# Cross-attention scores in four matmuls on row quarters, with the order of a group and the PSUM banks dealt anew

**Profiler page.** The page is one execution under the profiler, slowest core; times in us unless marked ns, Lnnn a source line. Parts: engine busy times, 40 slices in busy tenths (PEclk is TensorE's granted clock), DMA queues, the critical chain, the costliest instruction groups (busy, mean ns, idle before and its releaser), DMA issues.

```text
span 1078.5 us, 27678 instructions
## 1 busy us (share of the span) xinstructions
PE 982.9 (91%) x8834; PEld 672.0 (62%) x8834; DVE 717.1 (66%) x2414; ACT 473.8 (44%) x1382; POOL 450.2 (42%) x1655
## 2 busy tenths in 40 slices
PE   5589999999999999999999998899999997999992
PEld 2236666666666666666666666566666665665551
DVE  6478888888888888888888854556565654422224
ACT  1173555555555555555555521444444442302221
POOL 0001777777777777777777730111111130201113
PEclk9799999999999999999999999999999998799996
DMA  5002400000000000000000005000000015000112
GB/s 145 0 1 92 119 0 0 0 0 0 0 0 0 0 0 0 0 0 0 0 0 0 0 2 235 21 23 23 22 21 21 0 59 234 26 23 30 39 39 83
DMA packets 15911, 34.00 MB, mean 32 GB/s; under 512 B 6944, under 2 KB 10912, under 8 KB 14688
## 3 DMA queue, kind: packets, MB, share of 16 engines
q1 hardware_dynamic: 13760, 28.04, 7.7%
q0 software_dynamic: 2112, 5.51, 1.7%
HBM read 29.87 MB, written 5.51 MB: 33 GB/s over the span
## 4 chain that ended last, share of the span: by engine, by line
PE 84%; DVE 6%; issue 4%; ACT 3%; DMA 2%; POOL 1%; POOLq 0%; SPq 0%; DVEq 0%; ACTq 0%
PE bank L516 9%; PE spread_banks L621 8%; PE spread_banks L556 5%; PE bank L578 4%; PE bank L605 4%; PE bank L593 4%; PE spread_banks L521 4%; PE bank L548 4%; PE bank L565 4%; PE bank L570 4%; PE spread_banks L792 3%; DVE gram_w L1004 3%; PE spread_banks L759 2%; PE bank L817 2%; PE bank L506 2%
## 5 line engine op out<-in xcount | busy, mean ns | idle before, releaser
L1090 DVE TENSOR_REDUCE arena<-spread_banks 112x1 f32<-112x375 f32 x128 | 70.0, 547 | 79.3 <-PE spread_banks L621 78.5
L1544 POOL TENSOR_TENSOR arena<-tables,small 128x448 f32<-128x448 f32 x32 | 29.8, 933 | 218.5 <-PE spread_banks L621 177.2
L621 PE MATMUL spread_banks<-tables,arena 128*112 128x375 f32 x256 | 104.6, 492 | 9.3 <-ACT arena L1374 7.1
L1374 ACT ACTIVATE arena<-spread_banks,arena 112x375 f32<-112x375 f32 x128 | 73.0, 578 | 61.0 <-DVE arena L1090 60.8
L1342 ACT ACTIVATE q_now<-q_one,cols 128x16 f32<-128x16 f32 x112 | 34.4, 307 | 131.1 <-DVE q_one L1027 131.1
L516 PE MATMUL bank<-m_b,p_bd 128*128 128x128 f32 (+1 forms) x338 | 89.6, 347 | 1.1 <-POOL p_bd L1525 1.1
L516 PE MATMUL bank<-outer,p_bd 128*128 128x128 f32 x336 | 88.4, 345 | 0.0
L1317 ACT COPY s_b<-bank 128x512 f32<-128x512 f32 x113 | 66.1, 585 | 23.0 <-PE bank L516 16.3
L1525 POOL TENSOR_TENSOR p_bd<-q_now,mask_b 128x128 f32<-128x128 f32 x112 | 45.5, 406 | 57.1 <-ACT q_now L1342 56.7
L1476 POOL COPY now<-tables 128x53 f32 (+1 forms) x113 | 25.9, 229 | 101.2 <-DVE tables L964 96.9
L578 PE MATMUL bank<-gram_w,k_bd 128*128 128x64 f32 x224 | 45.5, 285 | 16.0
(11 more groups left out here) (275 smaller groups left out, 2540.3 us busy)
## 6 DMA issues: line engine op xcount, KB each, us to landing
tables<-in_w_r SPq DMA_DIRECT2D x8, 1536.0 KB, 11.0
arena<-in_ctx_t SPq DMA_DIRECT2D x8, 375.0 KB, 3.2
rows_dram<-in_c_zero SPq DMA_DIRECT2D x1, 1792.0 KB, 8.3
arena<-rows_dram POOLq DMA_DIRECT2D x14, 128.0 KB, 2.3
out_dram<-w_out POOLq DMA_DIRECT2D x14, 128.0 KB, 2.0
arena<-in_w_shared SPq DMA_DIRECT2D x1, 1536.0 KB, 6.7
mask_i<-in_mask SPq DMA_DIRECT2D x8, 187.5 KB, 3.5
arena<-in_xt SPq DMA_DIRECT2D x1, 896.0 KB, 4.9
```

Of the source, the lines that this page charges most:

```text
L621: mm(bank[hh % 3][0:L, 0:S2], q_bd[g % 2][:, h, :], k_t[par][:, g, :], start=True, stop=True).then_inc(sc_ready, 1)
L1090: v.tensor_reduce(row_max[g % 2][0:L, h:h + 1], bank[hh % 3][0:L, 0:S2], AX.X, ALU.max, negate=True).then_inc(max_ready, 1)
L1374: a(prob[h][0:L, :], bank[hh % 3][0:L, 0:S2], ACT.Exp, bias=row_max[g % 2][0:L, h:h + 1]).then_inc(exp_ready, 1)
```

**Old kernel.**

| what | value |
| --- | --- |
| median of 3 runs | 1080.17 us (1079.27 to 1080.49) |
| profiled execution: its own time, its span | 1080.06 us, 1078.5 us |
| granted TensorE clock, whole span | 0.971 |
| attention loop, 678.4 to 893.2 us of the span | 214.8 us |
| busy in the loop: TensorE, VectorE, ScalarE, GpSimd | 206.8, 129.7, 94.9, 33.2 us |
| granted TensorE clock in the loop | 1.00 |
| exponential, L1374, mean of one (128 of them) | 578 ns |
| mask work, L1069, L1071, L1073, mean of one each | 345, 355, 474 ns |

**Computes.**

```python
def _L0_xattn_ref(query, key, value, mask, Wq, bq, Wk, bk, Wv, bv, Wo, bo):
    B, L, D, H = (4, 512, 256, 16); DK = D // H
    nb = query.shape[0]
    def proj(x, W, b):
        return (x @ W.T + b).reshape(nb, -1, H, DK).transpose(0, 2, 1, 3)
    q = proj(query, Wq, bq)
    k = proj(key, Wk, bk)
    v = proj(value, Wv, bv)
    score = jnp.einsum('bhqd,bhkd->bhqk', q, k) / jnp.sqrt(DK)
    score = jnp.where(mask[:, None, :, :] == 0, -1000000000.0, score)
    p = jax.nn.softmax(score, axis=-1)
    x = jnp.einsum('bhqk,bhkd->bhqd', p, v)
    return x.transpose(0, 2, 1, 3).reshape(nb, -1, H * DK) @ Wo.T + bo
```

**Modification.** TensorE computes the four scores of a group in a row, each over the 32 rows of its own head, into four banks of their own (0 to 3), once all exponentials of the group before are done. The transposes of probabilities move to banks 4 and 5, the values to bank 6, and the key projection, the value projection and the turned outputs share bank 7. The order within a group is changed on TensorE, VectorE and ScalarE accordingly.

```diff
@@ -611,22 +611,21 @@
                               start=(m == 0), stop=(m == MC - 1))
                 last.then_inc(vp_ready, 1)
 
-            def score(b, par, g, h):
-
-                hh = 4 * g + h
-                if h == 0:
-                    pe.wait_ge(qbd_ready, LEAD + b * 4 + (g + 1))
-                    pe.wait_ge(kp_moved, LEAD + b * 4 + (g + 1))
-                pe.wait_ge(exp_ready, LEAD + b * H + max(hh - 2, 0))
-                mm(bank[hh % 3][0:L, 0:S2], q_bd[g % 2][:, h, :], k_t[par][:, g, :],
-                   start=True, stop=True).then_inc(sc_ready, 1)
+            def scores(b, par, g):
+
+                pe.wait_ge(qbd_ready, LEAD + b * 4 + (g + 1))
+                pe.wait_ge(kp_moved, LEAD + b * 4 + (g + 1))
+                pe.wait_ge(exp_ready, LEAD + b * H + 4 * g)
+                for h in range(4):
+                    mm(bank[h][0:L, 0:S2], q_bd[g % 2][32 * h:32 * h + 32, h, :], k_t[par][32 * h:32 * h + 32, g, :],
+                       start=True, stop=True).then_inc(sc_ready, 1)
 
             def turn_probs(b, g, h):
 
                 pe.wait_ge(exp_ready, LEAD + b * H + (4 * g + h + 1))
                 pe.wait_ge(pt_moved if h % 2 == 0 else pt_copied, LEAD + b * 8 + (2 * g + h // 2))
                 for k in range(KC):
-                    last = nc.tensor.transpose(bank[3 + h % 2][0:KW, k * L:(k + 1) * L],
+                    last = nc.tensor.transpose(bank[4 + h % 2][0:KW, k * L:(k + 1) * L],
                                                prob[h][0:L, k * KW:(k + 1) * KW], ident[0:L, 0:L])
                 last.then_inc(pt_ready, 1)
 
@@ -639,7 +638,7 @@
                     pe.wait_ge(o_copied, LEAD + b)
                 for k in range(KC):
                     for h in range(4):
-                        last = mm(bank[5][32 * h:32 * h + 32, g * L:(g + 1) * L], v_t[par][0:KW, k, 4 * g + h, :],
+                        last = mm(bank[6][32 * h:32 * h + 32, g * L:(g + 1) * L], v_t[par][0:KW, k, 4 * g + h, :],
                                   prob_t[g % 2][0:KW, k, h * L:(h + 1) * L], start=(k == 0), stop=(k == KC - 1),
                                   skip_group_check=True)
                 last.then_inc(pv_ready, 1)
@@ -655,28 +654,36 @@
 
                 nxt = b + 1
                 for g in range(4):
-                    for h in range(4):
-                        if g < 3:
-                            score(b, par, g + 1, h)
-                        elif not last:
-                            score(nxt, 1 - par, 0, h)
-                        turn_probs(b, g, h)
-                        if h == 0 and not last:
-                            pe.wait_ge(kp_moved, LEAD + nxt * 4 + g)
-                            if g == 0:
-                                pe.wait_ge(ctx_in[1 - par], loads * 32)
-                            k_project(nxt, 1 - par, g, bank[6])
-                        if h == 0 and g == 1 and not first:
+                    if g < 3:
+                        scores(b, par, g + 1)
+                    elif not last:
+                        scores(nxt, 1 - par, 0)
+                    turn_probs(b, g, 0)
+                    turn_probs(b, g, 1)
+                    if g == 0 and not first:
+                        values(b - 1, 1 - par, 3)
+                    if not last:
+                        if g == 0:
+                            pe.wait_ge(ctx_in[1 - par], loads * 32)
                             pe.wait_ge(vp_moved, LEAD + b * KC + KC)
-                            turn_values(b - 1)
-                        if h == 1 and g > 0:
-                            values(b, par, g - 1)
-                        elif h == 1 and not first:
-                            values(b - 1, 1 - par, 3)
-                        if h == 2 and g > 0 and not last:
+                        elif g == 1:
                             pe.wait_ge(att_ready, LEAD + b)
+                        else:
                             pe.wait_ge(vp_moved, LEAD + nxt * KC + (g - 1))
+                        k_project(nxt, 1 - par, g, bank[7])
+                    turn_probs(b, g, 2)
+                    turn_probs(b, g, 3)
+                    if g > 0:
+                        values(b, par, g - 1)
+                        if not last:
+                            pe.wait_ge(kp_moved, LEAD + nxt * 4 + (g + 1))
                             v_project(nxt, 1 - par, g - 1, bank[7])
+                    elif not first:
+                        if last:
+                            pe.wait_ge(vp_moved, LEAD + b * KC + KC)
+                        else:
+                            pe.wait_ge(kp_moved, LEAD + nxt * 4 + 1)
+                        turn_values(b - 1)
 
 
             pe.wait_ge(yt_ready, L // PAIR + 1)
@@ -719,14 +726,14 @@
             pe.wait_ge(q_moved, 4)
             pe.wait_ge(q_copied, 4)
             pe.wait_ge(cleared, 2)
-            for h in range(4):
-                score(0, 0, 0, h)
+            scores(0, 0, 0)
             batch(0, 0, 1, first=True)
             with pe.Fori(0, B // 2 - 1) as i:
                 batch(i * 2 + 1, 1, i + 2)
                 batch(i * 2 + 2, 0, i + 2)
             batch(B - 1, 1, None, last=True)
             values(B - 1, 1, 3)
+            pe.wait_ge(att_ready, LEAD + B - 1)
             turn_values(B - 1)
 
             pe.wait_ge(att_ready, LEAD + B)
@@ -1087,7 +1094,7 @@
             def maximum(b, g, h):
                 hh = 4 * g + h
                 dve.wait_ge(sc_ready, LEAD + b * H + (hh + 1))
-                v.tensor_reduce(row_max[g % 2][0:L, h:h + 1], bank[hh % 3][0:L, 0:S2], AX.X,
+                v.tensor_reduce(row_max[g % 2][0:L, h:h + 1], bank[h][0:L, 0:S2], AX.X,
                                 ALU.max, negate=True).then_inc(max_ready, 1)
 
             def move_probs(b, g, h):
@@ -1095,7 +1102,7 @@
                 dve.wait_ge(pt_ready, LEAD + b * H + (4 * g + h + 1))
                 dve.wait_ge(pv_ready, LEAD + b * 4 + (g - 1))
                 v.tensor_copy(prob_t[g % 2][0:KW, :, h * L:(h + 1) * L],
-                              bank[3 + h % 2][0:KW, 0:KC * L].rearrange("p (k q) -> p k q", k=KC)).then_inc(pt_moved, 1)
+                              bank[4 + h % 2][0:KW, 0:KC * L].rearrange("p (k q) -> p k q", k=KC)).then_inc(pt_moved, 1)
 
             def divide(b):
                 dve.wait_ge(ot_ready, LEAD + b + 1)
@@ -1108,21 +1115,22 @@
             def batch(b, par, loads, first=False, last=False):
                 nxt = b + 1
                 for g in range(4):
+                    if g == 0 and not last:
+                        prepare_mask(nxt, 1 - par, loads)
+                    if g == 1 and not first:
+                        divide(b - 1)
                     for h in range(4):
-                        if h == 3 and g > 0 and not last:
-                            move_v(nxt, 1 - par, g - 1, bank[7])
                         if g < 3:
                             maximum(b, g + 1, h)
                         elif not last:
                             maximum(nxt, 0, h)
-                        if h % 2 == 0:
-                            move_probs(b, g, h)
-                        if h == 1 and not last:
-                            if g == 0:
-                                prepare_mask(nxt, 1 - par, loads)
-                            move_k(nxt, 1 - par, g, bank[6])
-                        if h == 1 and g == 1 and not first:
-                            divide(b - 1)
+                        if h == 0:
+                            move_probs(b, g, 0)
+                    if not last:
+                        move_k(nxt, 1 - par, g, bank[7])
+                    move_probs(b, g, 2)
+                    if g > 0 and not last:
+                        move_v(nxt, 1 - par, g - 1, bank[7])
 
 
             dve.wait_ge(now_ready, L + 1)
@@ -1364,32 +1372,33 @@
             def copy_values(b):
                 act.wait_ge(pv_ready, LEAD + b * 4 + 4)
                 act.wait_ge(ot_ready, LEAD + b)
-                nc.scalar.copy(o_raw.rearrange("p g q -> p (g q)"), bank[5][:, 0:4 * L]).then_inc(o_copied, 1)
+                nc.scalar.copy(o_raw.rearrange("p g q -> p (g q)"), bank[6][:, 0:4 * L]).then_inc(o_copied, 1)
 
             def exponent(b, g, h, fresh=False):
                 hh = 4 * g + h
                 act.wait_ge(max_ready, LEAD + b * H + (hh + 1))
                 if not fresh:
                     act.wait_ge(pt_ready, LEAD + b * H + (hh - 3))
-                a(prob[h][0:L, :], bank[hh % 3][0:L, 0:S2], ACT.Exp, bias=row_max[g % 2][0:L, h:h + 1]).then_inc(exp_ready, 1)
+                a(prob[h][0:L, :], bank[h][0:L, 0:S2], ACT.Exp, bias=row_max[g % 2][0:L, h:h + 1]).then_inc(exp_ready, 1)
 
             def copy_probs(b, g, h):
                 act.wait_ge(pt_ready, LEAD + b * H + (4 * g + h + 1))
                 act.wait_ge(pv_ready, LEAD + b * 4 + (g - 1))
                 nc.scalar.copy(prob_t[g % 2][0:KW, :, h * L:(h + 1) * L],
```

(11 more changed lines are left out.)

**Effect.** New time over old: 0.9574, so faster.

The kernel after takes 1033.62 us (median of four runs, 1033.13 to 1034.19) where the kernel before takes 1079.72 (1078.44 to 1080.49): a ratio of 0.9574, 95% interval 0.9558 to 0.9591. The profiled execution has a span of 1031.5 us at a mean granted clock of 0.968.

A forecast was written before the change was run, and what follows sets the result against it. TensorE's summed work was taken to bound the cross-attention stage: start 3.5 us, seven batches 142 and the last 16.5 make 162 in place of 214.8. Some 50 us fall away, giving 1030 us, range 1022 to 1044.

The forecast's parts named there:

- Four scores take 0.8 us: Cross-attention scores on row quarters: two rounds of passes take 0.63 us, plus about half of 0.43 for unhidden weights.
- The array then has 19.4 us of work a batch: TensorE's summed work per cross-attention batch after the change: about 19.4 us, with four scores at 0.8 us.
- a batch is 20.3 us: Cross-attention batch after the change: TensorE limits at 4.9 us a group, except the mask group at about 5.3.
- The group with the mask work grows to about 5.3 us: Cross-attention group with 1.2 us of VectorE mask work: the one group TensorE does not limit, about 5.3 us.
- A batch was about 26.3 us before: Cross-attention before the change: TensorE's scores, probability turns, projections, values and turned values sum to about 26.3 us a batch.
- The start takes 3.5 us, seven batches 142, the last 16.5: Cross-attention stage after the change: start 3.5 us, seven batches 142, and a last batch bound by the chain, 16.5.
- 162 us in place of 214.8: Whole cross-attention stage: 162 us after the change against 214.8 before; some 50 us fall away, allowing for unplanned waits.
- The barrier's chain is 4.1 us, below TensorE's own 4.9: Next scores wait for four exponentials: 0.95 us, four maxima and a copy at about 0.48, exponential 0.58; TensorE's group 4.9.
- Strongest way to the other side: Scores run serially: 2.52 us stay, barrier and mask group add about 0.8 a batch; 1086 us, chance of slower 0.03.

**Why the prediction was right, and where its terms were off.**

The forecast was 1030 us in a range of 1022 to 1044, faster by some 50 us, because four scores on row quarters would run at once and take 0.8 us in place of 2.52. Measured were 1033.62 us, 46.1 us faster, and the main cause is the one forecast: the four scores of a group take 0.83 us on the chain of waits where they took 2.52. With the row quarters alone undone, and order, barrier and banks kept, the kernel took 1074.5 us. So about 41 of the 46 us belong to the row quarters. The order and the banks by themselves are worth about 4, of which the attention stage shows 1.2 and the unchanged stages behind it 2.9.

- **"Four scores take 0.8 us."** Measured 0.83 us, with four passes under way at once, against 2.52 for four over 128 rows: a factor of 3.04. The Trainium skill, in TensorE: Matmul & The Clock Gate (Part 3: Packing small matmuls), gives 3.07 for four row tiles with 512 columns; this case's 375 columns come out near it. The prediction had 0.63 us for two rounds of passes and some 0.2 for weights that are not hidden, taken as half of the 0.43 us of a row-quarter set in the scan. The half was a guess, but the term is real: one score over 32 rows by itself, between full-array work, took 0.81 us in place of 0.63, and the loads of the row quarters start only with the scores. What the prediction did not see is that this comes with the change of the array's split, and so falls on the neighbours too.
- **"The array then has 19.4 us of work a batch", and a batch is 20.3 us.** This is the step that missed: measured 21.9. (Its own terms, three groups of 4.95 us and one of 5.3, add up to 20.15.) The terms of the sum for work that the diff only moved were taken as they stood before. The transposes behind the quartered scores take 0.84 us for two, not 0.64, and the value projection behind the column-quartered values 1.06, not 0.88. Over the three groups with a value projection that is 0.6 + 0.5 us. What is paid is a change of the array's split: with the scores put back on 128 rows, the transposes behind them fell to 0.64 us again. Behind row-quarter scores the first load of weights starts 0.01 us ahead of its transpose, behind full-array scores 0.31 us ahead. By the Trainium skill, in TensorEngine Tiling (Array Packing), Key Properties, changing the tiling mode drains TensorE; the traces agree, at 0.18 to 0.20 us a change. The scan of the kernel before already had a price for it: a column-quarter set takes 0.36 us behind full-array work and the same 0.22 behind another column-quarter set (start us, us, what):

```profile
304.02 0.36 PE bank L548 x8
304.38 0.22 PE bank L512 x8
```

- **"The group with the mask work grows to about 5.3 us."** Measured 5.8 to 6.0, another 0.5 us or more a batch. The prediction ended that group with the exponentials. In the trace it ends with VectorE's copy of the keys and then the turned outputs, which wait for that copy because they now share bank 7 with the keys.
- **"A batch was about 26.3 us before."** Measured from score to score it was 28.25. The sum had the score behind the values at 0.63 us (it took 0.81, the same 0.18 four times a batch), and left out one wait a batch for an exponential, about 1.1 us. So both batches were taken 1.6 to 2 us too short, and the difference, 6.0 forecast and 6.35 measured, came out near by cancelling. That is luck in the sum, not in the mechanism.
- **"The start takes 3.5 us, seven batches 142, the last 16.5."** Measured 4.1, 155.2 and 18.3. Of the 13 us on the seven batches 11 are the 1.6 a batch above, and about 2 are the granted clock, which stood at 0.51 from 678.7 to 689.1 us and made the second group 7.55 us long. With TensorE kept busy in its idle time there the clock stayed at 1.00, that group took 4.61 us and the kernel 1029.5. The last batch was taken as four rounds of the exponentials' chain; from the end of its values to the first transpose of the finished attention there are 2.1 us more.
- **"162 us in place of 214.8."** The two stages were not cut alike: 162 ran to the end of the last batch, 214.8 to the last score. Cut alike, at the first transpose of the finished attention, the stage went from 221.0 to 177.6 us. So the stage gave 43.4 us and not 52.8. Another 3.5 us came in the unchanged stages behind, where the clock was 0.92 and not 0.89; the forecast had nothing there, and no run shows a cause. Without them the time would have been some 1037 us, still in the range.
- **"The barrier's chain is 4.1 us, below TensorE's own 4.9, so it costs nothing outside the mask group."** The conclusion held: the steady groups of 5.36 us are TensorE from end to end. The sum behind it did not: its terms (0.95, five times 0.48, 0.58) add up to 3.93, and the row named for the 0.48 has 547 ns for a maximum. In the last batch, which has no projections and is bound by this chain, a full group lasts 4.09 us; in a steady group the last exponential ends 4.5 us after the scores begin. It holds by little. With the values moved ahead of the transposes, 0.71 us later for the first of them, the chain through VectorE bounded the group at 5.66 to 5.75 us. The seven batches before the last grew by 7.0 us, and the kernel took 1047.8, some of it by a lower clock in the last batch and behind.
- **"Strongest way to the other side: the four run one after another, 1086 us."** The run with 128 rows is just that serial case, but it took 1074.5 us: the barrier and the mask group, priced at 0.8 us a batch, made TensorE wait 0.2 us a batch while a group is 6.85 us long.

**What to carry to other kernels.**

Row quarters pay only side by side. The same 32-row scores one at a time between full-array work took as long as 128-row ones (0.81 us with the change of split, against 0.63), each made the work behind it 0.19 us longer, and the kernel went from 1078 to 1180 us. Count the changes of split as terms of the sum, ahead of and behind every packed set, and re-read each neighbour's duration for its new place in the order. Then check the chain through the next engines: after the change 0.71 us of delay ahead of VectorE's copies made that chain the limit, though VectorE is busy for only 130 of the stage's 178 us.

**What the runs showed of the hardware that was not expected.**

- With scores of 32 rows standing alone, the granted clock fell to its lower level for long stretches while the records show TensorE busy for 15 to 16 us of every 16: a mean clock of 0.913 over the span against 0.971, about 142 us more at half clock. Up to 71 of the 102 us lost come from that. In the kernel after, with the same 32-row scores four at a time, the clock was 1.00 from about 689 us to the end of the stage. No run shows why lone ones bring it down.
- The clock fell at the start of the stage in the kernel after, at 678.8 us, behind 2.1 us of idling, and stayed low through 2.7 us more. In the kernel before, and in the one with the scores put back on 128 rows, the same 2.1 us left it at 1.00, so the idling alone does not explain the fall. Filling both gaps kept the clock up and won about 3 us.
